# Transposing the normalized x and the attention probabilities by DMA instead of on TensorE, in a fused attention and FFN kernel

## The chip, the cores and the metric

The kernel runs on one NeuronCore of a Trainium2 chip, in one launch. The metric is the device time of the launch in microseconds (us), here the time of that one core. Tensors live in HBM; the core has 128 partitions of SBUF and eight PSUM banks of 128 x 512 float32. TensorE (PE) multiplies, VectorE (DVE), ScalarE (ACT) and GpSimd (POOL) work on whole tiles, and SyncE (SP) issues most of the DMAs. Each engine runs its own list of instructions in order, and the engines wait for each other by semaphores. GpSimd does not read PSUM in this kernel.

## The reference

For 16 batches of 512 tokens x 512 features, float32 in and out (`attn` with 64-wide state and action, causal; FFN with 1408 inner columns and 4-bit weights in groups of 128):

```python
xn = _layernorm(x, axis=-1)
# attention
state = einsum('blh,hr->blr', xn, Ws);  action = einsum('blh,hr->blr', xn, Wa)
q = where(causal, einsum('bir,bjr->bij', state, action) / sqrt(64), -inf)
weights = softmax(q, axis=-1)
s = einsum('bih,ho->bio', einsum('bij,bjh->bih', weights, xn), Wo.T) + bo
# FFN
gate, up = split(einsum('bsh,oh->bso', xn, dequant(gate_up_packed, gate_up_scales)))
y = einsum('bsi,hi->bsh', silu(gate) * up, dequant(down_packed, down_scales))
g = silu(y / sqrt(mean(y * y, -1) + 1e-6))
return x + s * g
```

## The kernel before, in words

All is written out by hand: one list of calls for each engine and for each of two kinds of batch (the first, which also unpacks the weights, and a later one, used 15 times), with a semaphore wait in front of each instruction that needs one. `run_batches` goes over the 16 batches and then once more for what is left over.

To keep float32 accuracy with fp16 matmuls, x, the values, the probabilities and the hidden activations are each held as a high and a low fp16 part. The normalized x of a batch is needed with the features on the partitions (`x16[:, parity, part, k, :]`, four tiles k of 128 features x 512 tokens, double buffered over batches by `parity`).

A later batch has on PE:

- the FFN: 11 steps i of 128 inner columns. `gate(i, k)` and `up(i, k)` are two 512-column matmuls each for k = 0..3 into one of three PSUM banks (`ring`, L376). Between two values of k the bank is multiplied by a ratio of the scales: the gate banks by ACT (L911), the up banks by DVE (L1381). Then `gate_tanh` (ACT), `gate_product` and `hidden` (DVE), `hidden_parts` (POOL, L1753 and L1755), and `down(i, k)`, two matmuls into one of four banks `y` (L401, L402), again scaled between steps (ACT L933, DVE L1415). `tokens_back` turns y back to token layout with float32 transposes (L409).
- the attention: everything in a single PSUM bank, `aux`, in the order of the list `AUX_LATER` (`AUX_FIRST` for the first batch). A slot may begin when the slot before it has been read out (`aux_bank_free`). Kinds of slot: V (values of a token tile, 12 matmuls; read by ACT L956 and DVE L1433), E (scores of query tile n; DVE takes the maximum L1437 and the bias L1441, ACT the exponential L962 into `prob`), F (transposes the n+1 probability blocks, L485; read by ACT L973 and DVE L1447 into `pt_hi` and `pt_lo`), G (probabilities times values, 3(n+1) matmuls; read by DVE L1456), T (transposes one feature tile of the next batch's normalized x, L491; read by ACT L859 and DVE L1249 into `x16`), SA (state and action of the next batch, 12 matmuls; read by ACT L875, L876, L880 and DVE L1347, L1349). `aux_half(index, part)` is one half of slot `index`; for E, F and T, part 0 is the whole.

A transpose here is a float32 matmul of a 128 x 128 block with the identity. F has 1 + 2 + 3 + 4 = 10 of them in each of 16 batches, T has 16 in each of 15 batches.

SP issues the loads and stores, in order: `xn` of the next batch after the last T slot (L248), x again for the final addition (L254), the stores (L258, L261). DVE computes the statistics and the normalization (`next_bn`, `next_stats`, `next_norm`), POOL the inverse deviation (`next_rstd`), the RMS factors (`rms`) and the final addition (`add_x`, L1785).

```python
                    if kind == "T":
                        xt_low(b + 1, 1 - par, n, aux)
```

is DVE's part of a T slot; the matching line on ACT calls `xt_high`.

Of the kernel before, what the change touches and what calls it, by code (L numbers as in the profile page):

```python
# [8 lines left out]
F16 = mybir.dt.float16  # L9
# [10 lines left out]
AUX_FIRST = [("V", 0), ("V", 1), ("E", 0), ("V", 2), ("E", 1), ("X", 6), ("F", 0), ("V", 3), ("X", 7), ("W", 3), ("G", 0),  # L20
             ("F", 1), ("X", 8), ("E", 2), ("G", 1), ("X", 9), ("F", 2), ("W", 4), ("E", 3), ("X", 10), ("G", 2), ("W", 5),
             ("T", 0), ("F", 3), ("T", 1), ("G", 3), ("T", 2), ("T", 3), ("SA", 0)]
AUX_LATER = [("V", 0), ("V", 1), ("E", 0), ("V", 2), ("E", 1), ("F", 0), ("V", 3), ("G", 0), ("F", 1), ("E", 2), ("G", 1),
             ("F", 2), ("E", 3), ("G", 2), ("T", 0), ("F", 3), ("T", 1), ("G", 3), ("T", 2), ("T", 3), ("SA", 0)]


def gated_attention_ffn(nc, x, Ws, Wa, Wo, bo, gu_packed, gu_scales, down_packed, down_scales, out):
# [3 lines left out]
    P = 128  # L31
# [21 lines left out]
    with ctx:  # L53
# [56 lines left out]
        pt_hi = sb("pt_hi", [P, SEQ], F16)  # L110
        pt_lo = sb("pt_lo", [P, SEQ], F16)
# [26 lines left out]
        def ring_of(tile):  # L138
# [11 lines left out]
                     for n in range(2))  # L150
# [33 lines left out]
        ready = {k: sem(f"{k}_ready") for k in ("SA", "V", "E", "F", "G", "T")}  # L184
        action_twice = sem("action_twice")
        sa_hi, sa_lo, vhi_done, vlo_done, max_done, nb_done, exp_done, pthi_done, ptlo_done, rinv_done, att_done = (
            sem(n) for n in ("sa_hi", "sa_lo", "vhi_done", "vlo_done", "max_done", "nb_done", "exp_done", "pthi_done",
                             "ptlo_done", "rinv_done", "att_done"))
        xthi_done, xtlo_done = sem("xthi_done"), sem("xtlo_done")
        sq_done, msq_done, r2_done, r2s_done, ytanh_done, fa_done, fb_done, add_done = (  # L190
# [20 lines left out]
        def aux_slot(index, b, more):  # L211


            slot = aux_list(b)[index]
            return None if slot[0] in ("SA", "T") and not more else slot
# [20 lines left out]
        def _(sp):  # L236
# [7 lines left out]
            def iteration(b, par, work, prev, more):  # L244
                if more:

                    sp.wait_ge(ready["T"], 4 * b + 4)
                    sp.dma_start(xn[:, :, :], x_v[b + 1]).then_inc(xin_loaded, 16)  # L248
                if prev:
                    for t in range(TT):  # L250

                        wait(sp, add_done, 4 * (b - 1) + max(t - 1, 0))
                        sp.wait_ge(wd_done, PAIRS)
                        sp.dma_start(fin[:, 4 + t % 2, :], x_v[b - 1][:, t, :])\  # L254
                          .then_inc(xr_loaded[t % 2], 16)
                        if t >= 1:
                            sp.wait_ge(add_done, 4 * (b - 1) + t)
                            sp.dma_start(out_v[b - 1][:, t - 1, :], fin[:, t - 1, :])\  # L258
                              .then_inc(stored[t - 1], 16)
                    sp.wait_ge(add_done, 4 * (b - 1) + TT)  # L260
                    sp.dma_start(out_v[b - 1][:, TT - 1, :], fin[:, TT - 1, :])\  # L261
                      .then_inc(stored[TT - 1], 16)
# [7 lines left out]
        def _(pe):  # L270
# [69 lines left out]
            def iteration(b, par, work, prev, more):  # L340
                def gate(i, k):
# [12 lines left out]
                    if i == 0:  # L354
                        pe.wait_ge(xtlo_done, 4 * b + k + 1)
# [56 lines left out]
                def aux_bank_free(index):  # L412
# [5 lines left out]
                    if kind == "T":  # L418
                        pe.wait_ge(xtlo_done, 4 * (b + 1) + n + 1)
                    elif kind == "SA" and is_first(b):  # L420
# [3 lines left out]
                    elif kind == "X":  # L424
                        pe.wait_ge(gu_done, n + 1)
                    elif kind == "W":
                        pe.wait_ge(wd_done, n + 1)
                    else:
                        pe.wait_ge({"V": vlo_done, "E": exp_done, "F": ptlo_done, "G": att_done}[kind], 4 * b + n + 1)

                def aux_half(index, part):
# [6 lines left out]
                    if part == 0:  # L438
# [3 lines left out]
                        if kind == "SA":  # L442
                            pe.wait_ge(xtlo_done, 4 * (b + 1) + TT)
                        if kind == "G":
                            pe.wait_ge(ptlo_done, 4 * b + n + 1)
                            if n == 0 or n == 3:
                                pe.wait_ge(vlo_done, 4 * b + n + 1)
                    if kind in ("SA", "V", "G"):
# [9 lines left out]
                        else:  # L458
                            for j in range(n + 1):
                                jj = slice(j * P, (j + 1) * P)  # L460
                                products += [(pt_hi[:, jj], v_hi[:, j, :]), (pt_lo[:, jj], v_hi[:, j, :]),
                                             (pt_hi[:, jj], v_lo[:, j, :])]
# [19 lines left out]
                    elif kind == "F":  # L482
                        pe.wait_ge(exp_done, 4 * b + n + 1)
                        for j in range(n + 1):
                            last = nc.tensor.transpose(aux[:, j * P:(j + 1) * P], prob[:, n % 2, j * P:(j + 1) * P],  # L485
                                                       ident[:, :])
                        last.then_inc(ready[kind], 1)
                    elif kind == "T":
                        pe.wait_ge(xn_done, 4 * (b + 1) + 4)
                        for t in range(TT):  # L490
                            last = nc.tensor.transpose(aux[:, t * P:(t + 1) * P], xn[:, t, n * P:(n + 1) * P],  # L491
# [1359 lines left out]
```

## Time and profile before

| | |
|---|---|
| time of the runs, median of 3 | 1431.63 us (1430.99 to 1433.59) |
| the profiled execution, its own time | 1430.45 us |
| its span, first to last instruction | 1428.7 us |
| granted TensorE clock, mean | 0.994 |
| PE busy | 1366.2 us, 96% |
| DVE, ACT, POOL busy | 1152.3 (81%), 1044.1 (73%), 495.3 us (35%) |
| moved by DMA | 54.32 MB, 38 GB/s on average |

How to read it: busy times are of an engine's own instructions. The ends of matmuls are modelled and a matmul of 512 columns is shown with 380 ns while the next one starts about 216 ns after it, so what a matmul costs is read from the distance of two starts in the timeline, not from its mean duration. "PEld" is the loading of weights, beside PE. Rows of waits name the instruction that waited and the one that ended the wait. Everything below is about an execution of 1430.45 us; the runs' median lies 1.2 us above it.

### The profile page before, as it was taken

Reading aid. Unit: us, or ns where it says so; the run is one execution under the profiler, and the core shown is the slowest. Engines: PE = TensorE matmul, PEld = TensorE weight load, DVE = VectorE, ACT = ScalarE, POOL = GpSimd, SP = SyncE. Lnnn points to the kernel's source line nnn. Section 1 sums busy time; section 2 is a strip of 40 time slices with the busy share of each in tenths; the row PEclk is TensorE's granted clock in tenths of the full one; section 3 lists DMA queues with packets and bytes.
Section 4 is the critical chain, followed back from the end, with each engine's and each line's share of the span. In section 5 each row is a group of like instructions: output and inputs, shape, how many; then the busy total and the mean of one; then the engine's idle time right before and its main releaser. Section 6 shows DMA issues by size and latency. Waiting matters only on the chain. (4 is left out here: it accounts for less than half of the span.)

```text
span 1428.7 us, 19981 instructions
## 1 busy us (share of the span) xinstructions
PE 1366.2 (96%) x6707; PEld 643.9 (45%) x6707; DVE 1152.3 (81%) x1939; ACT 1044.1 (73%) x1884; POOL 495.3 (35%) x720
## 2 busy tenths in 40 slices
PE   3899999999999999999999999999999999999994
PEld 3444444444444444444444444444444444444441
DVE  6886887978779697887978788696877979788685
ACT  3577867868687776877768687786868777686775
POOL 2021342334333233442334434233333333334234
PEclk9999999999999999999999999999999999999998
DMA  4001011020200202011020201102020020201002
GB/s 135 1 1 45 1 38 52 16 74 1 89 1 15 75 1 89 1 48 42 15 75 1 89 1 36 54 16 74 1 81 9 16 74 1 89 1 38 23 16 89
DMA packets 32165, 54.32 MB, mean 38 GB/s; under 512 B 6319, under 2 KB 6842, under 8 KB 32062
## 3 DMA queue, kind: packets, MB, share of 16 engines
q1 hardware_dynamic: 27630, 51.69, 10.8%
q10 hardware_dynamic: 4432, 1.34, 0.4%
q8 instruction: 54, 0.88, 0.3%
q14 instruction: 49, 0.40, 0.1%
HBM read 36.24 MB, written 16.78 MB: 37 GB/s over the span
## 5 line engine op out<-in xcount | busy, mean ns | idle before, releaser
L376 PE MATMUL ring<-x,w_gu 128*128 128x512 f16 x2816 | 739.7, 380 | 12.4 <-DVE ring L1381 3.4
L1381 DVE TENSOR_SCALAR ring<-ring,ratio 128x512 f32<-128x512 f32 x528 | 394.9, 754 | 151.4 <-PE ring L376 149.0
L911 ACT ACTIVATE ring<-ring,ratio 128x512 f32<-128x512 f32 x528 | 349.0, 665 | 136.2 <-PE ring L376 132.1
L376 PEld LDWEIGHTS ring<-x,w_gu 128*128 128x128 f16 x2816 | 253.1, 98 | 335.6 <-DVE ring L1381 52.5
L1753 POOL CAST h_hi<-h 128x512 f16<-128x512 f32 x176 | 113.6, 645 | 725.7 <-DVE h L1404 725.7
L933 ACT ACTIVATE y<-y,ratio_d 128x512 f32<-128x512 f32 x480 | 307.2, 665 | 48.0 <-PE y L402 48.0
L401 PE MATMUL y<-h_hi,wd 128*128 128x512 f16 x704 | 267.1, 379 | 2.8 <-POOL h_lo L1755 2.8
L402 PE MATMUL y<-h_lo,wd 128*128 128x512 f16 x704 | 267.1, 379 | 0.0
L1755 POOL TENSOR_TENSOR h_lo<-h,h_hi 128x512 f16<-128x512 f32 x176 | 211.6, 1202 | 14.1
L466 PE MATMUL aux<-wo_hi,x 128*128 128x512 f16 x512 | 153.1, 381 | 0.2 <-DVE a_lo L1349 0.2
L1390 DVE SCALAR_TENSOR_TENSOR th<-th,ring 128x512 f32<-128x512 f32 x176 | 120.1, 683 | 25.0 <-ACT th L922 24.1
L1404 DVE SCALAR_TENSOR_TENSOR h<-ring,sc_h,th 128x512 f32<-128x512 f32 x176 | 130.8, 743 | 7.7 <-PE ring L376 7.3
L1415 DVE TENSOR_SCALAR y<-y,ratio_d 128x512 f32<-128x512 f32 x160 | 120.2, 751 | 16.1 <-PE y L402 16.1
L922 ACT ACTIVATE th<-ring,sc_tanh 128x512 f32<-128x512 f32 x176 | 120.7, 686 | 5.1 <-PE ring L376 3.2
L401 PEld LDWEIGHTS y<-h_hi,wd 128*128 128x128 f16 x704 | 69.0, 98 | 81.3 <-POOL h_lo L1755 3.5
L402 PEld LDWEIGHTS y<-h_lo,wd 128*128 128x128 f16 x704 | 69.0, 98 | 77.4
L466 PE MATMUL aux<-wo_lo,x 128*128 128x512 f16 x256 | 97.3, 380 | 0.0
L466 PEld LDWEIGHTS aux<-wo_hi,x 128*128 128x128 f16 x512 | 50.1, 98 | 61.7 <-issue 1.1
L956 ACT ACTIVATE v_hi<-aux 128x512 f16<-128x512 f32 x64 | 38.7, 605 | 53.3 <-PE aux L466 53.3
L1785 POOL TENSOR_TENSOR fin<-fin 128x512 f32<-128x512 f32 x60 | 75.2, 1264 | 0.0
L1478 DVE SCALAR_TENSOR_TENSOR fin<-fin,r2s,att 128x512 f32<-128x512 f32 x64 | 53.0, 829 | 21.0 <-ACT fin L991 20.8
L466 PE MATMUL aux<-v_hi,pt_hi 128*128 128x512 f16 x160 | 60.7, 379 | 0.0
(150 smaller groups left out, 1470.7 us busy)
## 6 DMA issues: line engine op xcount, KB each, us to landing
fin<-in_L_attn_x_dram SPq DMA_DIRECT2D x64, 256.0 KB, 3.0
out_dram<-fin SPq DMA_DIRECT2D x64, 256.0 KB, 2.1
xn<-in_L_attn_x_dram SPq DMA_DIRECT2D x15, 1024.0 KB, 5.8
xn<-in_L_attn_x_dram SPq DMA_DIRECT2D x4, 256.0 KB, 5.5
att<-in_L_attn_Wo_dram SPq DMA_DIRECT2D x1, 1024.0 KB, 9.3
fin<-_ffn_gate_up_packed_dram ACTq DMA_DIRECT2D x2, 352.0 KB, 4.9
fin<-n_L_ffn_down_packed_dram ACTq DMA_DIRECT2D x1, 352.0 KB, 10.1
bias<-in_L_attn_bo_dram SPq DMA_DIRECT2D x1, 256.0 KB, 9.8
```

What stands on the lines that cost most here:

```text
L376: last = nc.tensor.matmul(bank[:, :], w_gu[:, k, o:o + P], x16[:, parity, part, k, :], start=(k == 0 and part == 0), stop=(part == 1), ski ...
L401: nc.tensor.matmul(y[k][:, :], w, h_hi[:, hs, :], start=(ii == 0), stop=False, skip_group_check=True)
L402: nc.tensor.matmul(y[k][:, :], w, h_lo[:, hs, :], start=False, stop=True, skip_group_check=True)\
L466: last = nc.tensor.matmul(aux[:, :], lhs, rhs, start=(m == 0), stop=(m == count - 1))
L911: nc.scalar.activation(bank[:, :], bank[:, :], ACT.Copy, scale=ratio[:, G % STEPS, k:k + 1])\
L922: nc.scalar.activation(th[:, G % 2, :], ring_of(2 * G)[:, :], ACT.Tanh, scale=sc_tanh[:, n:n + 1])\
L933: nc.scalar.activation(y[k][:, :], y[k][:, :], ACT.Copy, scale=ratio_d[:, k, ii:ii + 1])\
L1381: nc.vector.tensor_scalar(bank[:, :], bank[:, :], ratio[:, n, k:k + 1], None, ALU.mult)\
L1390: nc.vector.scalar_tensor_tensor(th[:, G % 2, :], th[:, G % 2, :], 1.0, ring_of(2 * G)[:, :], ALU.add, ALU.mult).then_inc(gated_done, 1)
L1404: nc.vector.scalar_tensor_tensor(h32[:, G % 2, :], ring_of(2 * G + 1)[:, :], sc_h[:, n:n + 1], th[:, G % 2, :], ALU.mult, ALU.mult).then_i ...
L1415: nc.vector.tensor_scalar(y[k][:, :], y[k][:, :], ratio_d[:, k, ii:ii + 1], None, ALU.mult)\
L1755: nc.gpsimd.tensor_tensor(h_lo[:, s, :], h32[:, G % 2, :], h_hi[:, s, :], ALU.subtract).then_inc(hlo_done, 1)
```

## The change

1. The slots F and T leave the `aux` lists, with their ten and sixteen float32 transposes a batch, `pt_hi` and `pt_lo` and their readers on ACT and DVE. The very first batch's x is still transposed on PE (L286).
2. x: ACT (`x_high`) and DVE (`x_low`) now make the two fp16 parts in token layout, from `xn` in SBUF into `x_parts`, one token tile t after another; SP's `turn_x(t)` transposes both parts of the tile in one DMA, 128 x 1024 fp16 within SBUF, into `x16`. PE waits for `x_turned` before the SA slot and the next batch's first gate.
3. Probabilities: POOL (`prob_parts`) makes the two parts from `prob` in SBUF, a cast and a subtraction of (n+1) x 128 columns each; SP's `turn_p(n)` transposes them in one DMA, 128 x 256(n+1) fp16, into `pt`, double buffered. Slot G(n) waits for `p_turned`, and E(n)'s exponential for `plo_done` of tile n-2.
4. SP's list is written out: loads, stores and transposes in one order. The next batch's `xn` load waits for the last `x_low` and stands first in a batch, behind all four stores of the batch before.
5. Every engine's call lists are new, for both kinds of batch.

The diff, cut to its core; of the call lists only SP's for a later batch is shown:

```diff
-AUX_LATER = [("V", 0), ("V", 1), ("E", 0), ("V", 2), ("E", 1), ("F", 0), ("V", 3), ("G", 0), ("F", 1), ("E", 2), ("G", 1),
-             ("F", 2), ("E", 3), ("G", 2), ("T", 0), ("F", 3), ("T", 1), ("G", 3), ("T", 2), ("T", 3), ("SA", 0)]
+AUX_LATER = [("V", 0), ("V", 1), ("E", 0), ("V", 2), ("E", 1), ("V", 3), ("G", 0), ("E", 2), ("G", 1), ("E", 3), ("G", 2),
+             ("G", 3), ("SA", 0)]
...
+        x_parts = sb("x_parts", [P, TT, 2, HID], F16)
+        p_parts = sb("p_parts", [P, 2, 2 * SEQ], F16)
+        pt = sb("pt", [P, 2, 2 * SEQ], F16)
...
+                def load_next():
+                    if more:
+                        if is_first(b):
+                            sp.wait_ge(ready["T"], KT)
+                        else:
+                            sp.wait_ge(xlo_done, 4 * b)
+                        sp.dma_start(xn[:, :, :], x_v[b + 1]).then_inc(xin_loaded, 16)
+
+                def load_x(t):
+
+                    wait(sp, add_done, 4 * (b - 1) + max(t - 1, 0))
+                    sp.wait_ge(wd_done, PAIRS)
+                    sp.dma_start(fin[:, 4 + t % 2, :], x_v[b - 1][:, t, :]).then_inc(xr_loaded[t % 2], 16)
+
+                def store(t):
+                    sp.wait_ge(add_done, 4 * (b - 1) + t + 1)
+                    sp.dma_start(out_v[b - 1][:, t, :], fin[:, t, :]).then_inc(stored[t], 16)
+
+                def turn_x(t):
+
+                    if not more:
+                        return
+                    G = STEPS * b - 1
+                    if t == 0 and G >= 0:
+                        sp.wait_ge(gate_done[G % 2], 4 * (G // 2) + 4)
+                        sp.wait_ge(up_done[G % 2], 4 * (G // 2) + 4)
+                        sp.wait_ge(ready["V"], 4 * b)
+                    sp.wait_ge(xlo_done, 4 * b + t + 1)
+                    dst = x16[:, 1 - par, :, :, t * P:(t + 1) * P].rearrange("p a k n -> p (a k) n")
+                    sp.dma_start_transpose(dst, x_parts[:, t, :, :].rearrange("p a h -> p (a h)"))\
+                      .then_inc(x_turned[t], 16)
+
+                def turn_p(n):
+                    cols = (n + 1) * P
+                    sp.wait_ge(plo_done, 4 * b + n + 1)
+                    wait(sp, ready["G"], 4 * b + n - 1)
+                    dst = pt[:, n % 2, 0:2 * cols].rearrange("p (m i) -> p m i", i=P)
+                    sp.dma_start_transpose(dst, p_parts[:, n % 2, 0:2 * cols]).then_inc(p_turned[n % 2], 16)
+
...
+                load_next()
+                turn_p(0)
+                load_x(0)
+                turn_p(1)
+                load_x(1)
+                turn_p(2)
+                turn_x(0)
+                turn_p(3)
+                store(1)
+                load_x(2)
+                turn_x(1)
+                load_x(3)
+                turn_x(2)
+                turn_x(3)
+                store(2)
+                store(0)
+                store(3)
...
                         if kind == "SA":
-                            pe.wait_ge(xtlo_done, 4 * (b + 1) + TT)
+                            for t in range(TT):
+                                pe.wait_ge(x_turned[t], 16 * (b + 1))
                         if kind == "G":
-                            pe.wait_ge(ptlo_done, 4 * b + n + 1)
+                            pe.wait_ge(p_turned[n % 2], 16 * (2 * b + n // 2 + 1))
...
+                def x_high(t):
+
+                    if not more:
+                        return
+                    act.wait_ge(xn_done, 4 * (b + 1) + t + 1)
+                    wait(act, x_turned[t], 16 * b)
+                    nc.scalar.activation(x_parts[:, t, 0, :], xn[:, t, :], ACT.Copy, scale=XSCALE).then_inc(xhi_done, 1)
...
+                def x_low(t):
+                    if not more:
+                        return
+                    dve.wait_ge(xhi_done, 4 * b + t + 1)
+                    nc.vector.scalar_tensor_tensor(x_parts[:, t, 1, :], xn[:, t, :], XSCALE, x_parts[:, t, 0, :],
+                                                   ALU.mult, ALU.subtract).then_inc(xlo_done, 1)
...
+                def prob_parts(n):
+
+                    cols = (n + 1) * P
+                    src, dst = prob[:, n % 2, 0:cols], p_parts[:, n % 2, :]
+                    pool.wait_ge(exp_done, 4 * b + n + 1)
+                    wait(pool, p_turned[n % 2], 16 * (2 * b + n // 2))
+                    nc.gpsimd.tensor_copy(dst[:, 0:cols], src).then_inc(phi_done, 1)
+                    pool.wait_ge(phi_done, 4 * b + n + 1)
+                    nc.gpsimd.tensor_tensor(dst[:, cols:2 * cols], src, dst[:, 0:cols], ALU.subtract)\
+                        .then_inc(plo_done, 1)
```

PE, a later batch. Before, the stretch behind slot G(2) with the slots T(0) and F(3): `aux<-ident,xn` is T(0), `aux<-ident,prob` is F(3), `ring` are gate and up, `y` is down.

```order
L376 MATMUL ring<-x,w_gu 128x512 [waits up_scaled1]
L376 MATMUL ring<-x,w_gu 128x512
L491 MATMUL aux<-ident,xn 128x128 [waits xn_done,att_done]
L491 MATMUL aux<-ident,xn 128x128 x3
L401 MATMUL y<-h_hi,wd 128x512 [waits y_scaled0,hlo_done]
L402 MATMUL y<-h_lo,wd 128x512
L376 MATMUL ring<-x,w_gu 128x512 [waits gated_done]
L376 MATMUL ring<-x,w_gu 128x512
L376 MATMUL ring<-x,w_gu 128x512 [waits up_scaled1]
L376 MATMUL ring<-x,w_gu 128x512
L485 MATMUL aux<-ident,prob 128x128 [waits exp_done,xtlo_done]
L485 MATMUL aux<-ident,prob 128x128 x3
```

The change, the end of the stretch between slot E(3) and slot G(3), of which G(3)'s first half is the last four rows. Between the last matmul of E(3) and G(3) stand 49 matmuls of 512 columns: the nine of G(2) and 20 calls of gate, up and down.

```order
L463 MATMUL y<-h_hi,wd 128x512 [waits y_scaled3]
L464 MATMUL y<-h_lo,wd 128x512
L438 MATMUL ring<-x,w_gu 128x512 [waits gate_scaled1]
L438 MATMUL ring<-x,w_gu 128x512
L438 MATMUL ring<-x,w_gu 128x512 [waits h_done]
L438 MATMUL ring<-x,w_gu 128x512
L438 MATMUL ring<-x,w_gu 128x512 [waits up_scaled1]
L438 MATMUL ring<-x,w_gu 128x512
L527 MATMUL aux<-v_hi,pt 128x512 [waits vlo_done,p_turned1,att_done]
L527 MATMUL aux<-v_hi,pt 128x512
L527 MATMUL aux<-v_lo,pt 128x512
L527 MATMUL aux<-v_hi,pt 128x512 x2
```

T and F are gone from PE, and G(3) now waits for a DMA, `p_turned1`. The other distances of which the prediction speaks, counted in the call lists of a later batch: from the end of `up(9, 0)` to the SA slot 34 matmuls; between two slots of `aux`, four calls (8 matmuls) from V(1) to E(0), from E(0) to V(2) and from G(0) to E(2), where before the first two had five and nine calls. DVE's `x_low(3)` stands right behind `up_scale(9, 0)`, POOL's `prob_parts(3)` behind `hidden_parts(5)`, and DVE's `next_bn(0)`, the first reader of the loaded `xn`, behind `up_scale(0, 0)` and its part of V(0).

SP, one later batch. Before:

```order
L248 DMA xn<-in_L_attn_x_dram 128x4x512 [waits T_ready]
L254 DMA fin<-in_L_attn_x_dram 128x512 [waits wd_done,add_done] x2
L258 DMA out_dram<-fin 128x512 [waits add_done]
L254 DMA fin<-in_L_attn_x_dram 128x512 [waits wd_done,add_done]
L258 DMA out_dram<-fin 128x512 [waits add_done]
L254 DMA fin<-in_L_attn_x_dram 128x512 [waits wd_done,add_done]
L258 DMA out_dram<-fin 128x512 [waits add_done]
L261 DMA out_dram<-fin 128x512 [waits add_done]
```

The change, from the second load of x for the addition (`pt` is `turn_p`, `x` is `turn_x`) to the next batch's load of `xn`:

```order
L285 DMA_TRANSPOSE pt<-p_parts 128x6x128 [waits G_ready,plo_done]
L277 DMA_TRANSPOSE x<-x_parts 128x8x128 [waits V_ready,xlo_done,up_done1,gate_done1]
L285 DMA_TRANSPOSE pt<-p_parts 128x8x128 [waits G_ready,plo_done]
L264 DMA out_dram<-fin 128x512 [waits add_done]
L260 DMA fin<-in_L_attn_x_dram 128x512 [waits wd_done,add_done]
L277 DMA_TRANSPOSE x<-x_parts 128x8x128 [waits xlo_done]
L260 DMA fin<-in_L_attn_x_dram 128x512 [waits wd_done,add_done]
L277 DMA_TRANSPOSE x<-x_parts 128x8x128 [waits xlo_done] x2
L264 DMA out_dram<-fin 128x512 [waits add_done] x3
L254 DMA xn<-in_L_attn_x_dram 128x4x512 [waits xlo_done]
```

Eight transposes a batch have joined SP's list, and the load of `xn` has gone behind the last three stores.

## Rows read from the trace of the kernel before

**Rows 1.** The page's parts 1 and 2: busy time, and PE and its clock in 40 slices

```profile
PE 1366.2 (96%) x6707; PEld 643.9 (45%) x6707; DVE 1152.3 (81%) x1939; ACT 1044.1 (73%) x1884; POOL 495.3 (35%) x720
...
PE   3899999999999999999999999999999999999994
...
PEclk9999999999999999999999999999999999999998
```

**Rows 2.** Windows, a later batch: busy PE, PEld, DVE, ACT, POOL; clock; DMA share, GB/s

```profile
629.40:714.40 85.00, 83.95 (x410) 39.29 (x408) 69.48 (x117) 63.63 (x117) 30.77 (x44) 1.00 0.11 38
```

**Rows 3.** Groups by line: busy us, mean ns, idle before; the transposes that go

```profile
L491 PE MATMUL aux<-ident,xn 128*128 128x128 f32 x240 | 36.9, 276 | 9.5 <-DVE att L1456 9.4
...
L485 PE MATMUL aux<-ident,prob 128*128 128x128 f32 x160 | 28.8, 278 | 1.7
```

**Rows 4.** Timeline of PE: start, length, line, count, idle time before

```profile
614.14 0.66 PE L491 MATMUL aux<-ident,xn 128*128 128x128 f32 x4 [0.67 <-DVE att L1456]
614.63 0.38 PE L401 MATMUL y<-h_hi,wd 128*128 128x512 f16 x1
614.85 0.38 PE L402 MATMUL y<-h_lo,wd 128*128 128x512 f16 x1
615.06 1.03 PE L376 MATMUL ring<-x,w_gu 128*128 128x512 f16 x4
616.21 0.66 PE L485 MATMUL aux<-ident,prob 128*128 128x128 f32 x4
...
633.18 0.60 PE L491 MATMUL aux<-ident,xn 128*128 128x128 f32 x4
633.62 0.38 PE L401 MATMUL y<-h_hi,wd 128*128 128x512 f16 x1
```

**Rows 5.** Waits: total us, times, longest

```profile
PEld aux L485 <- DVE x L1249: 8.8, 15, 0.6
```

**Rows 6.** Groups by line and form: POOL's pair and addition, the readers of V

```profile
L1755 POOL TENSOR_TENSOR h_lo<-h,h_hi 128x512 f16<-128x512 f32 x176 | 211.6, 1202 | 14.1
...
L1753 POOL CAST h_hi<-h 128x512 f16<-128x512 f32 x176 | 113.6, 645 | 725.7 <-DVE h L1404 725.7
...
L1785 POOL TENSOR_TENSOR fin<-fin 128x512 f32<-128x512 f32 x60 | 75.2, 1264 | 0.0
...
L1433 DVE SCALAR_TENSOR_TENSOR v_lo<-aux,v_hi 128x512 f16<-128x512 f32 x64 | 44.0, 687 | 14.0 <-ACT v_hi L956 13.7
...
L956 ACT ACTIVATE v_hi<-aux 128x512 f16<-128x512 f32 x64 | 38.7, 605 | 53.3 <-PE aux L466 53.3
```

**Rows 7.** Groups by line and form: the chain behind slot E(3), and DVE's scaling

```profile
L1381 DVE TENSOR_SCALAR ring<-ring,ratio 128x512 f32<-128x512 f32 x528 | 394.9, 754 | 151.4 <-PE ring L376 149.0
...
L1441 DVE TENSOR_SCALAR nbias<-smax,q_minus 128x1 f32<-128x1 f32 x64 | 13.7, 214 | 2.3
...
L962 ACT ACTIVATION_READ_ACCUMULATOR prob<-aux,nbias,q_scale 128x1 f32 x64 | 12.8, 200 | 0.0
...
L962 ACT ACTIVATE prob<-aux,nbias,q_scale 128x512 f32<-128x512 f32 x16 | 12.3, 772 | 0.7 <-DVE nbias L1441 0.7
...
L1437 DVE TENSOR_REDUCE smax<-aux 128x1 f32<-128x512 f32 x16 | 11.1, 692 | 3.5 <-PE aux L480 3.5
```

**Rows 8.** DMA queues and issues: size, us from issue to landing

```profile
q10 hardware_dynamic: 4432, 1.34, 0.4%
...
fin<-in_L_attn_x_dram SPq DMA_DIRECT2D x64, 256.0 KB, 3.0
...
xn<-in_L_attn_x_dram SPq DMA_DIRECT2D x15, 1024.0 KB, 5.8
...
prob<-in_L_attn_Ws_dram ACTq DMA_DIRECT2D x1, 128.0 KB, 10.3
```

**Rows 9.** Groups by line: the nearest operations to x_low and x_high

```profile
L1486 DVE SCALAR_TENSOR_TENSOR fin<-fin 128x512 f32<-128x512 f32 x64 | 43.6, 681 | 0.1
...
L985 ACT ACTIVATE junk<-fin 128x512 bf16<-128x512 f32 x64 | 40.8, 637 | 0.1
```

More of the change, by code:

```diff
@@ L214, in aux_slot @@
             slot = aux_list(b)[index]
-            return None if slot[0] in ("SA", "T") and not more else slot
+            return None if slot[0] == "SA" and not more else slot
         def h_slot(G):
@@ new lines, in turn_p @@
+                def turn_p(n):
[4 more added lines that the diff above has]
+                    sp.dma_start_transpose(dst, p_parts[:, n % 2, 0:2 * cols]).then_inc(p_turned[n % 2], 16)
+                if not work:
+                    for t in range(TT + 1):
+                        if t < TT:
+                            load_x(t)
+                        if t:
+                            store(t - 1)
+                    return
@@ L562, in iteration @@
[L562 to L572 removed]
+                    up(3, 0)
+                    gate(4, 0)
+                    aux_half(9, 0)
+                    gate(3, 2)
+                    down(1, 2)
@@ new lines, in iteration @@
+                    up(8, 0)
+                    gate(9, 0)
+                    down(5, 2)
+                    down(5, 3)
+                    gate(8, 3)
+                    up(8, 1)
+                    down(6, 0)
+                    gate(9, 1)
+                    down(6, 1)
+                    down(6, 2)
+                    up(8, 2)
+                    gate(9, 2)
+                    down(6, 3)
+                    aux_half(18, 0)
+                    up(8, 3)
+                    down(7, 0)
@@ new lines, in iteration @@
+                    up_scale(8, 1)
+                    up_scale(8, 2)
+                    gate_product(8)
+                    x_low(0)
+                    hidden(8)
+                    up_scale(9, 0)
+                    gate_product(9)
+                    down_scale(6, 3)
+                    x_low(1)
+                    x_low(2)
+                    x_low(3)
+                    up_scale(9, 1)
+                    aux_read(19)
+                    down_scale(7, 3)
+                    up_scale(9, 2)
@@ L1622, in iteration @@
+                aux_read(2)
+                next_bn(2)
+                hidden(0)
+                down_scale(-1, 3)
+                up_scale(1, 0)
+                next_bn(3)
+                up_scale(1, 1)
                 aux_read(3)
-                next_bn(2)
+                next_stats()
+                gate_product(1)
+                up_scale(1, 2)
                 aux_read(4)
+                next_norm(0)
                 up_scale(2, 0)
                 hidden(1)
-                next_bn(3)
```

1023 lines of the change are left out of this document (462 added, 561 removed).

## The prediction

> **What bounds the kernel now.** I read the page's busy times and slices first: PE is busy 96% of the span, at nine tenths or more in every slice but the first and the last, at a clock of nine tenths or more [rows 1]. Then one later batch in the windows: of 85.00 us PE is busy 83.95, DVE 69.48, ACT 63.63, POOL 30.77, the clock at 1.00 [rows 2]. So PE is the bound by a wide margin, and what a PE instruction costs is the distance to the next start. In the timeline two matmuls of 512 columns lie between 614.63 and 615.06, 0.216 us each; four transposes lie between 633.18 and 633.62, 0.11 us each, though their mean duration reads 276 ns [rows 3, 4]. The groups give the counts: 240 transposes of x, 160 of probabilities [rows 3].
>
> **What PE loses.** 400 transposes x 0.11 = **44.0 us**. All of it is on the path, since PE hardly waits.
>
> **What PE no longer waits for.** In front of T(0) PE sat idle 0.67 us [rows 4], because `aux` was still being read by DVE for G(2); over 14 batches that is 9.4 us [rows 3]. F(3) came too early behind T(0): four ring matmuls from 615.06 would leave PE free at 615.92, F(3) starts at 616.21, so 0.29 us [rows 4]; the waits list has it 15 times, with 8.8 us on the weight load, which counts the load's normal gaps too [rows 5]. I take 15 x 0.29 = 4.4. Together **13.8 us**. In the changed list G(3) comes 15 matmuls (3.2 us) behind G(2), so this wait has no heir there.
>
> **What is added, and its cover.**
> - POOL: 1280 columns of cast and of subtraction a batch. By the 512-column pair, 645 + 1202 ns [rows 6], that is 2.5 x 1.85 = 4.6 us a batch, on 30.77 of 85. I cost it at nothing: POOL waited 725.7 us in total for h [rows 6]. If it delays `hidden_parts`, the next `down` is late.
> - DVE: `x_low` replaces a reader of PSUM; nearest row 681 ns [rows 9]. The reader of F goes. DVE comes to about 67.5 of 81 us, 83%. ACT: `x_high`, nearest row 637 ns [rows 9], with its F reader gone too. Both nothing.
> - The load of `xn` now waits on SP behind the last three stores. The last `add_x` ends about where the batch does (`hidden(9)` at 76.6 us of PE's list, then POOL 1.85 and twice 1.26 [rows 6]); the load lands 5.8 us after issue [rows 8], at about 6.6 us of the next batch. `next_bn(0)` stands behind DVE's part of V(0), at about 7.9. Cover 1.3 us, and PE needs DVE's next scaling only another 2 us later. Nothing, but thin.
> - SP: eight transposes a batch, from SBUF to SBUF. Four x transposes of 256 KB, and 64 to 256 KB for the probabilities. What matters is when they land. The trace has none, so I bound it.
>
> **How late may they land?** Two are tight. *p3*: 49 matmuls stand between E(3) and G(3), 49 x 0.216 = 10.6 us. In that time run the maximum 0.692, the bias 0.214, the exponential 0.772 + 0.200 [rows 7], and on POOL 0.645 + 1.202 [rows 6], together 3.7. For six handovers and an engine that is busy when asked I take 0.9. That leaves **6.0 us** for the DMA. *x3*: 34 matmuls from the end of `up(9, 0)` to SA are 7.3 us; less the scaling 0.754 [rows 7], `x_low` 0.68 [rows 9] and handovers 0.2 leaves **5.7 us**. Behind a late p3 waits all of PE; behind a late x3 too, since SA is in PE's list. p2 has about 11 us (exponential behind `down(2, 1)`, G(2) 14 us later), p0 and p1 more.
>
> **The landing time.** From below: 256 KB from HBM lands in 3.0 us, 1 MB in 5.8 [rows 8]. From above: 128 KB in 256-byte pieces took 10.3 us at the cold start [rows 8]. Packets: that queue's 4432 held its 16 engines 0.4% of 1428.7 us [rows 8], 20.6 ns each. If a 256 KB transpose moves as 1024 pieces of 256 bytes, that is 1024 x 20.6 / 16 = 1.3 us plus a fixed part below 3.0: about 4. If it is cut into 8192 pieces of 32 bytes at the same price each, 10.5 us plus the fixed part. I take about **4.5 us**, nearest to the 3.0-us row, because both sides are the core's own memory in rows of 256 bytes, and the 10.3-us row was issued into a busy start. Then neither deadline is missed, and PE pays nothing.
>
> A rule of the Trainium skill speaks against the change: the page "VectorE: DVE Perf Modes", section "The three transpose paths", gives the DMA crossbar 1309 ns for a 128 x 128 block of bf16 and TensorE 390 ns, and its rules say to use TensorE where PSUM will do. By the row TensorE's block costs PE 0.11 us, less than the page's figure. Were the DMA's price paid per block, eight in one transpose, p3 and x3 would take 10.5 us by that page, and the sum would be about 1521.
>
> **New handovers.** With T and F gone the slots of `aux` stand closer at the head of a batch. V(1) to E(0) has 8 matmuls, 1.73 us; the readers take 0.605 + 0.687 = 1.29 [rows 6], plus the tail of the last matmul (0.38 long against 0.216 [rows 4]) and three handovers, about 1.65 with both engines free. E(0) to V(2) is as close. These will sometimes miss. From below 0; from above three such places at T(0)'s 0.67 us in 15 batches, 30 us. I take 0.5 us a batch, nearer the low end since the readers just fit: **+7.5 us**.
>
> **Sum.** 1430.5 - 44.0 - 13.8 + 7.5 = 1380.2 us for the profiled execution; the median lies 1.2 us above it, **1381.4 us**. A later batch goes from 85.0 to about 81.6.
>
> **The rivals.**
> - *Slower: the transposes land late.* At 10.3 us, p3 misses by 4.3 and x3 by 4.6, and PE stands 8.9 us in each of 15 batches: 1381.4 + 133.5 = **1515 us**. For it: small pieces, the cold row; a price paid for each of the eight 128-blocks of a transpose would end as high. Against: the 3.0-us row, and light DMA traffic. The two waits add up, because work between them can't be pulled forward on PE. The gain of 50.2 us is used up at 50.2 / 15 = 3.35 us a batch, that is at a landing time of about 5.85 + 1.7 = 7.5 us. Chance 0.17.
> - *Between: landing in 5.9 to 7.5 us.* 1381 to 1431, in the middle 1406. Chance 0.12.
> - *Handovers and rings.* Three slots a batch stall as T(0) did: 1381.4 - 7.5 + 30 = **1404 us**. For it: the denser lists, DVE at 83%, thin cover of `next_bn`. Against: the rings get the same engines as before with less other work. Chance 0.12.
> - *The stalls come to nothing net:* transposes go but DMA and new waits together eat just the gain, so that the time stays within 0.2%: 1431.6. It needs the landing time to hit 7.4 to 7.6, or several mishaps. Chance 0.04.
> - That the transposes don't leave PE is excluded by PE's list, 400 fewer.
>
> **Numbers.** Forecast 0.55, its own range 1368 to 1396: below, no new handover waits and some fewer ring waits (1374 and 6 less); above, twice to three times the allowance. Two in ten may be left out; the late case at 1515 has 0.17 and the edge of the forecast about 0.03, so the range ends at 1430, where the middle case ends, and begins at 1367. A measurement of this kernel can tell about 0.2% (2.9 us) from no change. Faster by more than that: 0.55 + 0.12 + 0.12 = 0.79, less 0.01 for the upper end of the middle case, 0.78. Within: 0.04. Slower: 0.17 and that 0.01, 0.18.
>
> **What would show it.** Right: 6307 matmuls on PE in place of 6707; the distance between two batches' `state` reads near 81.6 us; transposes landing in 3 to 6 us; PE waits by DMA on `pt` and `x` near zero; in front of E(0) and V(2) a few tenths. Wrong: a wait of PE on a DMA in front of G(3) or SA of over 1 us in each batch (the landing time was mis-sized), DVE's statistics waiting for `xn` by over 3 us (the load's place), or a batch above 83 us with no DMA wait (rings or handovers).

## The result, and the profile after

The changed kernel takes **1367.89 us** (median of 4 runs, 1367.58 to 1368.16) beside 1432.11 us for the kernel before on the same chip (1430.99 to 1433.59): ratio **0.9551**, 95% interval 0.9534 to 0.9567. That is 64.2 us less, where 50.2 were forecast.

The page after, parts 1 to 3, and one part of its DMA issues (KB each, us from issue to landing):

```profile
PE 1309.8 (96%) x6307; PEld 608.7 (45%) x6307; DVE 1124.2 (82%) x1875; ACT 1026.1 (75%) x1820; POOL 593.2 (43%) x848
...
DMA packets 138529, 80.48 MB, mean 59 GB/s; under 512 B 112687, under 2 KB 113210, under 8 KB 138430
...
q1 hardware_dynamic: 133998, 77.92, 22.2%
...
xn<-in_L_attn_x_dram SPq DMA_DIRECT2D x15, 1024.0 KB, 5.5
...
pt<-p_parts SPq DMA_TRANSPOSE x64, 2.8
x<-x_parts SPq DMA_TRANSPOSE x60, 3.1
```

PE has 400 matmuls fewer than in [rows 1] and is still busy 96% of a shorter span: it is still the bound. The transposes land in 2.8 and 3.1 us. The windows, one later batch from one read of `state` to the next (columns as in [rows 2]), and on the timeline of ACT the first such read and the last:

```profile
532.30:613.20 80.90, 80.46 (x384) 37.16 (x383) 67.63 (x112) 62.65 (x113) 37.03 (x53) 1.00 0.24 61
```

```profile
127.91 0.59 ACT L908 ACTIVATE state<-aux 64x512 fp32r<-64x512 f32 x1 [2.31 <-PE aux L527]
...
1260.34 0.59 ACT L908 ACTIVATE state<-aux 64x512 fp32r<-64x512 f32 x1 [0.69 <-PE aux L527]
```

Fourteen batches lie between the two: (1260.34 - 127.91) / 14 = 80.89 us each, against 85.00 in [rows 2]. The batch lost 26 transposes, 2.9 us by the 0.11 of [rows 4], and PE's idle time in it went from 1.05 us (85.00 - 83.95) to 0.44 (80.90 - 80.46). The other 0.6 us stood between starts where the modelled end of the matmul before hides the gap, as the 0.29 us in front of F(3) in [rows 4].

The waits of PE after (us in total, times, longest):

```profile
PE ring L438 <- DVE ring L1406: 11.6, 37, 1.3
...
PE aux L539 <- DVE v_lo L1456: 1.2, 1, 1.2
PE aux L527 <- DMA x<-x_parts: 1.0, 1, 1.0
```

For one of the new DMAs PE waited once, 1.0 us in the whole launch. The first row has grown; in the kernel before it was

```profile
PE ring L376 <- DVE ring L1381: 3.4, 5, 2.2
```

Now the deadlines. The timeline of SP (issues, with the time SP is held), then of ACT (the exponential of E(2)), then of POOL, then of PE:

```profile
503.66 1.75 SPq L285 DMA_TRANSPOSE pt<-p_parts  x1
505.58 1.23 SPq L277 DMA_TRANSPOSE x<-x_parts  x1
508.80 1.23 SPq L285 DMA_TRANSPOSE pt<-p_parts  x1
...
516.39 8.11 SPq L277 DMA_TRANSPOSE x<-x_parts  x2
...
534.82 0.46 SPq L254 DMA_DIRECT2D xn<-in_L_attn_x_dram  x1
```

```profile
493.68 0.67 ACT L992 ACTIVATE prob<-aux,nbias,q_scale 128x384 f32<-128x384 f32 x1
494.24 0.20 ACT L992 ACTIVATION_READ_ACCUMULATOR prob<-aux,nbias,q_scale 128x1 f32 x1
```

```profile
498.44 0.86 POOL L1770 CAST h_hi<-h 128x512 f16<-128x512 f32 x1 [1.36 <-DVE h L1429]
499.38 1.16 POOL L1772 TENSOR_TENSOR h_lo<-h,h_hi 128x512 f16<-128x512 f32 x1
500.49 0.19 POOL L1794 TENSOR_TENSOR msq<-ssq,const 128x1 f32<-128x1 f32 x1
...
501.65 0.54 POOL L1805 TENSOR_TENSOR r2s<-r,unscale 128x1 f32<-128x1 f32 x1
502.13 0.50 POOL L1781 CAST p_parts<-prob 128x384 f16<-128x384 f32 x1
502.72 0.92 POOL L1783 TENSOR_TENSOR p_parts<-prob,p_parts 128x384 f16<-128x384 f32 x1
```

```profile
507.22 0.59 PE L527 MATMUL aux<-v_hi,pt 128*128 128x512 f16 x2
...
514.36 0.59 PE L527 MATMUL aux<-v_hi,pt 128*128 128x512 f16 x2
...
529.03 0.59 PE L527 MATMUL aux<-x,wsa_hi 128*128 128x512 f16 x2
```

p3 is issued at 508.80 and G(3) starts at 514.36: 5.56 us, 6.0 were predicted; it lands in 3.0, so 2.6 are spare. x3 has 5.7 us, as predicted: the second of the two transposes in the row at 516.39 ends SP's hold at 524.50 and takes 1.23 us, so it is issued at 523.3, and SA starts at 529.0; 2.6 are spare. But p2 is issued at 503.66 and G(2) starts at 507.22: **3.56 us**, where the prediction had "about 11". POOL shows why. The exponential is done at 494.4, 12.8 us ahead of G(2), but `prob_parts(2)` stands behind `add_x`, `hidden_parts` and the four operations of `rms`, and starts only at 502.13. About 0.5 us is all that was spare there. The load of `xn`, issued at 534.82, lands 5.5 us later; its first reader starts at 542.14: 1.8 us of cover, 1.3 predicted.

### The profile page after: what moved, and what is told of

It is laid out like the page before. It is cut to its first block and busy times, and to the rows that moved or that the text cites. A ratio compares the mean times of both kernels' runs of the same rounds, so it can differ in the third digit from the quotient of the medians.

```text
span 1366.0 us, 19311 instructions
## 1 busy us (share of the span) xinstructions
PE 1309.8 (96%) x6307; PEld 608.7 (45%) x6307; DVE 1124.2 (82%) x1875; ACT 1026.1 (75%) x1820; POOL 593.2 (43%) x848
## 2 busy tenths in 40 slices
DMA packets 138529, 80.48 MB, mean 59 GB/s; under 512 B 112687, under 2 KB 113210, under 8 KB 138430
## 5 line engine op out<-in xcount | busy, mean ns | idle before, releaser
L438 PE MATMUL ring<-x,w_gu 128*128 128x512 f16 x2816 | 735.4, 380 | 15.6 <-DVE ring L1406 11.6
L438 PEld LDWEIGHTS ring<-x,w_gu 128*128 128x128 f16 x2816 | 258.9, 98 | 349.9 <-DVE ring L1406 51.9
L1770 POOL CAST h_hi<-h 128x512 f16<-128x512 f32 x176 | 122.7, 697 | 587.1 <-DVE h L1429 587.1
L1772 POOL TENSOR_TENSOR h_lo<-h,h_hi 128x512 f16<-128x512 f32 x176 | 208.0, 1182 | 14.1
L1456 DVE SCALAR_TENSOR_TENSOR v_lo<-aux,v_hi 128x512 f16<-128x512 f32 x64 | 44.2, 690 | 63.5 <-ACT v_hi L986 63.4
L527 PE MATMUL aux<-v_hi,pt 128*128 128x512 f16 x320 | 95.5, 379 | 0.0
L527 PEld LDWEIGHTS aux<-wo_hi,x 128*128 128x128 f16 x512 | 50.2, 98 | 61.4 <-DVE v_lo L1456 2.8
L1503 DVE SCALAR_TENSOR_TENSOR fin<-fin,r2s,att 128x512 f32<-128x512 f32 x64 | 67.0, 1047 | 4.1 <-ACT fin L1024 3.7
```

Of the source, the lines that this page charges most:

```text
L438: last = nc.tensor.matmul(bank[:, :], w_gu[:, k, o:o + P], x16[:, parity, part, k, :], start=(k == 0 and part == 0), stop=(part == 1), ski ...
L527: last = nc.tensor.matmul(aux[:, :], lhs, rhs, start=(m == 0), stop=(m == count - 1))
L1770: nc.gpsimd.tensor_copy(h_hi[:, s, :], h32[:, G % 2, :]).then_inc(hhi_done, 1)
L1772: nc.gpsimd.tensor_tensor(h_lo[:, s, :], h32[:, G % 2, :], h_hi[:, s, :], ALU.subtract).then_inc(hlo_done, 1)
```

## The experiments

Twelve kernels ran, each beside the kernel before on the same chip (its medians 1431.7 to 1432.3 us). The lines of a few are shifted by what was added to them. In `pe_back` PE makes 400 more transposes, of the identity, whose results are overwritten; in the kernels named "late" SP writes a spare tile that nobody reads. The others compute what the reference does.

### What the transposes cost PE

`pe_back`: the changed kernel, with PE's 400 transposes back in front of G and SA.

```diff
+                        for j in range(16 if kind == "SA" else n + 1 if kind == "G" else 0):
+                            nc.tensor.transpose(aux[:, j % 4 * P:(j % 4 + 1) * P], ident[:, :], ident[:, :])
```

> The changed kernel with 400 float32 transposes of the identity put back on PE, in the aux bank right before slots G (n+1 each) and SA (16 each); their result is overwritten, all else as changed. Theory A (PE is full, the change pays by PE time): each costs its 0.11 us, so 1367.9 + 44 = 1412 us, still some 20 us below before, which is what the waits of slots T and F on the aux bank cost. Rival B (the new call lists made the gain, PE has room): under 15 us more, below 1383. Rival C (the aux waits were worth nothing): 1412 as A, but only if before's lists cost the other 20 us elsewhere, which this run alone can't tell.

Measured: 1410.04 us (1406.91 to 1411.65), ratio 0.9844 [0.9829, 0.9859]. That is 42.2 us over the changed kernel, 0.105 us for each transpose. The term of 44.0 stands. (PE's waits for DVE at the ring banks fell from 11.6 to 8.6 us in total, so the 42.2 is net of some 3 us.) It also shows that the other 22 us of the gain are not the transposes': with all 400 on PE this kernel is still 21.9 us faster than the one before.

### How late the transposes may land

`x3_late2` and `p3_late2`: two spare transposes, each awaited, on SP ahead of `turn_x(3)` or `turn_p(3)` in the later batches; `both_late2` has both, `x3_late1` one ahead of `turn_x(3)`, `p2_late1` one ahead of `turn_p(2)`.

```diff
+                def hold(times, src):
+                    for _ in range(times):
+                        sp.dma_start_transpose(spare[:, :].rearrange("p (m i) -> p m i", i=P), src)\
+                          .then_inc(spare_done, 16)
+                        held[0] += 1
+                        sp.wait_ge(spare_done, 16 * held[0])
```

> The changed kernel with two transposes into a spare tile ahead of turn_x(3) in each of 14 later batches, each landed before the next is issued, so that the real one goes out about 6.3 us later. By the changed trace it is issued 5.7 us before slot SA and lands in 3.1, so it has 2.6 us to spare. Theory A: PE stands 6.3 - 2.6 = 3.7 us in each of 14 batches, 52 us, 1420 us. Rival D (the plan has more slack than the one batch shows, or later waits shrink by as much): under 15 us more.

> The same delay ahead of turn_p(3), in 15 later batches. It is issued 5.6 us before slot G(3) and lands in 3.0, 2.6 us to spare. Theory A: 15 x 3.7 = 55 us more, 1423 us. Rival D: under 15 us more. If what SP holds back behind it (a store, a load of x, turn_x(1)) matters too, more than 70 us.

Measured: 1449.36 us, ratio 1.0124 [1.0109, 1.0139], and 1459.18 us, ratio 1.0191 [1.0176, 1.0207]. That is 81.5 and 91.3 us over the changed kernel, 1.6 times what was expected. The waits have the expected size. `x3_late2`'s wait, then its timeline of PE and its windows around one of them:

```profile
PE aux L542 <- DMA x<-x_parts: 50.7, 15, 3.9
```

```profile
554.40 1.01 PE L542 MATMUL aux<-x,wsa_hi 128*128 128x512 f16 x2 [3.48 <-DMA x<-x_parts]
...
560.33 0.60 PE L453 MATMUL ring<-x,w_gu 128*128 128x512 f16 x2
```

```profile
550.00:552.00 2.00, 0.92 (x5) 0.20 (x2) 2.00 (x4) 1.08 (x3) 0.16 (x1) 1.00 0.32 59
552.00:554.00 2.00, 0.00 (x0) 0.00 (x0) 1.10 (x2) 0.20 (x1) 1.92 (x3) 0.87 0.68 131
554.00:560.00 6.00, 5.60 (x14) 1.99 (x15) 0.00 (x0) 0.66 (x1) 2.12 (x2) 0.50 0.72 228
560.00:562.00 2.00, 2.00 (x10) 0.84 (x9) 0.93 (x2) 1.36 (x3) 0.00 (x0) 0.92 0.70 238
```

The column behind POOL's is the granted clock. PE stands 3.48 us, and the clock is at 0.50, the 1.2 GHz level, for the next 6 us: the pair of matmuls at 554.40 is shown with 1.01 us, the one at 560.33 with 0.60. So PE pays for the stand and then again for the slow stretch. This batch is among the worst: over the 6 us behind the stand the clock averages between 0.50 and 0.76 in the 14 batches. In `p3_late2` it is the same, with 3.65 us in front of G(3) and a mean clock of 0.968. Its 91.3 us lie above the 70 from which on the expectation would have blamed what SP holds back behind the transpose. The waits speak against that: 56.5 us in front of G(3), and PE's waits for DVE at the ring banks are 11.6 us (37 times), as in the changed kernel.

> The changed kernel with one spare transpose ahead of turn_x(3), 3.1 us later, against 2.6 us to spare. Theory A: 14 x 0.5 = 7 us of waiting, and if a short wait does not pull the granted clock down, no more: 1375 us. Rival F (every miss costs the clock as the 3.5-us waits did, 2.2 us on top): 14 x 2.7 = 38 us, 1406 us.

Measured: 1380.02 us, ratio 0.9634 [0.962, 0.9649], 12.1 us over the changed kernel, where 7 were expected. The wait totals 8.8 us over 15 times, 7.8 more than in the changed kernel. Two things make up most of the difference. A stand is counted from the modelled end of the matmul before, 0.16 us after the next one could have started (380 against 216 ns), which is 2.3 us in 14 batches. And one of the stands lasted 2.0 us, and the clock was slow behind it. The 6 us behind that stand, and behind one of 0.37 us:

```profile
778.23:784.23 6.00, 6.00 (x20) 2.35 (x21) 0.79 (x2) 1.67 (x3) 3.16 (x3) 0.72 0.52 153
861.28:867.28 6.00, 6.00 (x28) 2.74 (x29) 3.98 (x7) 4.05 (x7) 4.20 (x4) 1.00 0.26 95
```

Eight matmuls fewer in the same time are 1.7 us. So 7.8 + 2.3 + 1.7 = 11.8 of the 12.1 us are accounted for. The other 13 stands, of 0.36 to 0.84 us, left the clock at 1.00: they cost their own length and no more, where a stand of 3.5 us cost 1.6 times its length.

> Both delays of 6.3 us at once. The prediction held that the two waits add up. Theory A with what the single runs showed: 81 + 91 = 172 us more, 1540 us. Rival G (the first wait gives the other engines time, so the second is shorter): under 130 us more, below 1500 us.

Measured: 1523.43 us, ratio 1.0638 [1.062, 1.0656], 155.5 us over the changed kernel, against 172.8 for the two apart. The two waits do add up: PE stands 57.0 us in front of G(3) and 50.8 in front of SA, against 56.5 and 50.7 when each was alone. The time is a tenth less than the sum of the two costs, so the shortfall is not in the waits but in what follows them: over the 6 us behind its 29 stands the clock averages 0.72 to 0.77 in 26 cases and 1.00 in three, and never the 0.50 to 0.55 that the two single runs have in 11 of their 29.

> One spare transpose ahead of turn_p(2) in 15 later batches, so that it goes out about 3.1 us later. Read from the changed trace it is issued 3.6 us before slot G(2) and lands in 3.0, 0.5 us to spare. Theory A as the trace reads: 15 x 2.6 = 39 us more, 1407 us. By the prediction's own count (11 us to spare for p2) nothing would be lost: 1368 us.

Measured: 1406.69 us, ratio 0.9827 [0.9811, 0.9843], 38.8 over the changed kernel. Its waits on PE:

```profile
PE aux L542 <- DMA pt<-p_parts: 29.4, 15, 2.4
```

Of the 38.8 us, 29.4 are these waits and 2.5 the 0.16 us that each shown wait leaves out. Behind three of the 15 stands the clock was slow, 1.7 us each; behind the others it was not, though most were as long. The 6 us behind a stand of 2.00 us and behind one of 1.97:

```profile
517.15:523.15 6.00, 6.00 (x28) 2.65 (x29) 3.55 (x6) 2.98 (x5) 0.66 (x1) 1.00 0.95 168
600.12:606.12 6.00, 6.00 (x20) 2.35 (x21) 1.87 (x3) 1.31 (x3) 0.00 (x0) 0.72 0.71 165
```

One more landing of 3 us ahead of p2 is not hidden: 29.4 / 15 = 2.0 us a batch, so p2 is the tightest of the transposes, as the timeline after has it, and not the loosest of the three, as the prediction had it.

### What PE no longer waits for

`before_spread`: the kernel before, with T(0) and F(3) each one call later in PE's list, behind `down(5, 0)` and `gate(7, 3)`.

> The kernel before with two calls of PE's list for a later batch moved: T(0) behind down(5, 0) instead of in front of it, F(3) behind gate(7, 3). Theory A (the waits on the aux bank in front of T(0), 0.67 us, and F(3), 0.29 us, were a loss of their own): 0.43 of the first and all of the second go, 15 x 0.7 = 10 us less, 1422 us. Rival E (ring waits take their place, PE only waits elsewhere): 1432 us.

Measured: 1435.8 us, ratio 1.0024 [1.0014, 1.0034]. No gain, a small loss. The wait in front of T(0) shrank from 9.4 to 3.2 us in total and the one in front of F(3) went, and the waits at the ring banks grew (the kernel before had 3.4 and 2.1 us there):

```profile
PE ring L376 <- DVE ring L1381: 6.1, 19, 2.2
PE ring L376 <- DVE th L1390: 6.0, 16, 2.0
```

The wait did not belong to the slot. DVE is behind with its work in that stretch (in the kernel before it is busy 19.43 of the 20 us from 515 to 535, with T(0) at about 529), and PE meets it at one place or the next.

`x_only`: the kernel before, with x transposed by DMA as in the change and F still on PE. SP has a list with the x transposes in it; the other engines keep the old order.

```diff
-             ("F", 2), ("E", 3), ("G", 2), ("T", 0), ("F", 3), ("T", 1), ("G", 3), ("T", 2), ("T", 3), ("SA", 0)]
+             ("F", 2), ("E", 3), ("G", 2), ("N", 0), ("F", 3), ("N", 1), ("G", 3), ("N", 2), ("N", 3), ("SA", 0)]
```

(N does nothing on PE; `x_high` and `x_low` stand where ACT and DVE read the T slots.)

> The kernel before with one part of the change alone: x's parts made in token layout and transposed by DMA, slots T gone, everything else (slots F on PE, every call list but for the places of the four x parts) as before. Theory A: 240 transposes at 0.11 us are 26.4 us, and the waits in front of T(0) and F(3), 13.8 us, go with the T slots: 1432 - 40 = 1392 us. Rival B (the gain needs the new call lists): above 1410 us, with new waits on the rings or on x.

Measured: 1445.19 us, ratio 1.0085 [1.0069, 1.0102]: 240 transposes off PE, 26 us by the row, and 13 us slower. One batch of it in the windows, and PE's timeline where T(0) used to stand:

```profile
532.30:618.06 85.76, 82.94 (x393) 37.22 (x392) 69.99 (x117) 63.41 (x117) 31.46 (x44) 1.00 0.18 50
```

```profile
535.28 0.61 PE L421 MATMUL ring<-x,w_gu 128*128 128x512 f16 x2 [1.07 <-DVE ring L1424]
535.73 0.60 PE L529 MATMUL aux<-ident,prob 128*128 128x128 f32 x4
```

PE is idle 2.82 us of the batch, 1.05 in [rows 2]. Its waits at the ring banks, which were 3.4 and 2.1 us:

```profile
PE ring L421 <- DVE ring L1424: 29.2, 48, 2.2
PE ring L421 <- DVE th L1433: 12.4, 15, 2.0
```

With T gone PE comes to the next ring bank sooner, and DVE has not scaled it yet. In the old order the new parts alone cost more than they save.

Why is DVE behind? One guess was that its instructions on SBUF run slowly beside POOL's. In the kernel before, DVE's and POOL's timelines:

```profile
522.60 0.54 DVE L1243 TENSOR_SCALAR xn<-xn,mv,rstd 128x512 f32<-128x512 f32 x1
...
524.38 1.84 DVE L1243 TENSOR_SCALAR xn<-xn,mv,rstd 128x512 f32<-128x512 f32 x2
```

```profile
524.56 1.37 POOL L1755 TENSOR_TENSOR h_lo<-h,h_hi 128x512 f16<-128x512 f32 x1
```

The norm takes 0.54 us alone; of the pair at 524.38 the second started inside POOL's subtraction and took 1.38 (it ended at 526.2, as POOL did at 525.9). Two kernels test that, each moving one call on DVE, `next_norm(3)` or `gated_half(1)`, two calls later:

```diff
                 next_norm(2)
-                next_norm(3)
                 up_scale(6, 1)
                 gate_product(6)
+                next_norm(3)
```

> The kernel before with one call of DVE's list for a later batch moved: next_norm(3) behind gate_product(6). In the trace of before it starts while POOL's two-input h_lo runs and takes 1.38 us instead of 0.54, DVE is busy 9.84 and 9.68 of 10 us in that stretch, and the next thing that is late is the read of G(2), for which T(0) waits 0.67 us. Theory H (T(0)'s wait is DVE's backlog, of which this clash is the most): 15 x 0.8 = 12 us less, 1420 us. Theory A as first held (the aux bank's handover is the cause, DVE reads at once): no change, 1432 us.

Measured: 1428.34 us, ratio 0.9974 [0.9964, 0.9983]. The norm's mean went from 728 to 544 ns and the wait in front of T(0) from 9.4 to 5.8 us in total. So the clash was part of that wait, a third or so, and worth 4 us, not the 12 expected.

```diff
                 aux_read(7)
-                gated_half(1)
                 up_scale(4, 1)
                 gate_product(4)
+                gated_half(1)
```

> The changed kernel with one call of DVE's list moved: gated_half(1) behind up_scale(4, 1) and gate_product(4). In the changed trace it starts at 492.14 while POOL's addition runs (492.06 to 493.33) and takes 1.74 us instead of 0.75; PE then waits twice for the rings, 0.41 and 0.34 us a batch. Theory H (a DVE instruction with two SBUF inputs stands while POOL's runs, and PE pays): 15 x 0.75 = 11 us less, 1357 us. Rival I (PE's waits there come from the order of its own calls): 1368 us.

Measured: **1356.59 us** (1356.4 to 1356.72), ratio 0.9472 [0.9459, 0.9485]. It is the fastest of all, 75.7 us under the kernel before and 11.3 under the change. The group of that line, in the changed kernel and then in this one:

```profile
L1503 DVE SCALAR_TENSOR_TENSOR fin<-fin,r2s,att 128x512 f32<-128x512 f32 x64 | 67.0, 1047 | 4.1 <-ACT fin L1024 3.7
```

```profile
L1503 DVE SCALAR_TENSOR_TENSOR fin<-fin,r2s,att 128x512 f32<-128x512 f32 x64 | 52.1, 814 | 4.1 <-ACT fin L1024 3.7
```

DVE saves 14.9 us of work, PE's waits for DVE's ring scaling go from 11.6 us (37 times) to 4.9 (7 times), and 11.3 us of it reach the end.

Two more kernels put `x_only`'s list in another order, to keep its SBUF instructions clear of POOL's.

> x_only with DVE's list spread: next_norm(3) as in before_norm, x_low(0) behind gate_product(7), x_low(2) behind up_scale(8, 2), x_low(3) and gated(3) behind gate_product(9). x_only waited 2.5 us a batch more than before, on rings that DVE scaled late. Theory H (the order on DVE, not the DMA, took the gain): the waits shrink by 1.5 to 3 us a batch, 1400 to 1422 us. Rival J (x by DMA without the probabilities costs more than it saves in any order): above 1435 us.

> The kernel x_only (the kernel before, its x parts transposed by DMA alone, F on PE) with VectorE's list arranged so that the x_low pieces and the gated_half pieces stand clear of GpSimd's two-input instructions: next_norm(3) behind gate_product(6); x_low(0) behind up_scale(8,0); x_low(1) in front of hidden(7); gated_half(3) and x_low(2) behind up_scale(8,2); x_low(3) in front of hidden(8); gated(3) behind up_scale(9,1). Theory H (the order on VectorE took the gain of x_only): 1402 to 1425 us, under the kernel before. Rival J (x by DMA alone costs VectorE more than it saves PE in any order tried, since the backlog only moves): above 1435 us.

Measured: 1457.43 us, ratio 1.0177 [1.0163, 1.0191], and 1470.81 us, ratio 1.0278 [1.0249, 1.0307]. Both are slower than `x_only`. The first says little on the clash, since it did not remove it: DVE is busy 1171.9 us there, 13.3 more than in `x_only`, and PE's waits for its scaling are 56.0 us. In the second DVE is busy 1150.0 us, 8.6 less than in `x_only`, so the clashes did become fewer, but PE's waits (these are the top two) grew, against the theory that the clash took the gain:

```profile
PE ring L421 <- DVE ring L1424: 36.4, 49, 2.2
PE ring L421 <- DVE h L1447: 22.5, 29, 0.9
```

The second line is new at that size (0.8 us in `x_only`): `hidden(7)` and `hidden(8)`, which free the ring banks, had gone behind `x_low` pieces and `gated_half(3)`. Here the time at which DVE served each bank counted for more than its total work. Whether any order makes x by DMA alone pay stays open: three were tried, and all three lost.

## Why the prediction was right or wrong

- **What bounds the kernel: right.** PE before and after, 96%.
- **What PE loses: right.** 44.0 forecast, 42.2 measured by `pe_back`.
- **The landing time: right in its place, a little long.** 4.5 us taken, 3.1 measured for 256 KB. It was nearest to the 3.0-us load of the same size, as argued. The page's packets fit 256-byte pieces: 60 transposes of 256 KB and 64 of 64 to 256 KB are 26.2 MB more (80.48 against 54.32), which at 256 bytes is 102,400 packets, and the packets under 512 bytes rose from 6319 to 112,687, by 106,368. The Trainium skill's page "VectorE: DVE Perf Modes", section "The three transpose paths", has 1309 ns for one 128 x 128 block. Eight blocks in one transpose landed in 3.1 us here, not in the 10.5 us that eight times this figure would give (an estimate from it), so the price does not add up over the blocks of one DMA, and that rival was wrong here.
- **The deadlines: p3 and x3 right** (6.0 against 5.56, 5.7 against 5.7), **p2 wrong**: "p2 has about 11 us" counted from the exponential to G(2) and left out POOL's queue, where `add_x`, `hidden_parts` and `rms` stand ahead. 3.56 us were left. It cost nothing, since the DMA needs 3.0, and that was luck: by the 4.5 us of the prediction p2 would have been about 0.9 us late in each batch.
- **Cover of the `xn` load: right**, 1.8 us against 1.3.
- **The new work on POOL, ACT and DVE at nothing: right for the pieces themselves, not for where they put the others.** `x_low` took 683 ns (681 taken), `x_high` 635 (637). But in the new order DVE's `gated_half(1)` runs beside POOL's addition; the mean of that line rose from 829 to 1047 ns, and `after_move` shows that this clash cost 11.3 us. The prediction had no term for it.
- **What PE no longer waits for, 13.8 with no heir, and new handovers, +7.5: the steps that failed.** Together they gave 6.3 us of gain, and `pe_back` shows 21.9. The first had nearly the right size for a wrong reason. Read from start to start, the gaps on PE in front of T(0) and F(3) were 11.9 and 3.9 us in the launch before, 15.8 together, and they are gone. But T(0)'s wait was not the slot's own, it was DVE's lateness; moved or removed in the old lists, it comes back at the ring banks (`before_spread`, `x_only`). So what made it go must, by elimination, be the rewritten lists. The second named the wrong place. At the head of a batch the only such wait on PE is 1.2 us, once, and the weight load of E's first matmul waits 4.0 us for `v_lo` in total. What grew instead are PE's waits for DVE's scaling at the ring banks, from 3.4 to 11.6 us, and one call moved in `after_move` takes 6.7 of that away. That this growth of 8.2 is near the 7.5 is luck. The starts of PE's first and last matmul lie about 20 us closer together in `pe_back` than in the kernel before, with as many matmuls between them. 15.8 of that are the gaps at T(0) and F(3); the other 4 or so are the balance of many short gaps, some longer and more of them shorter, and were not taken apart.
- **The late rival's price: too low.** It counted a late transpose once; PE pays it up to 1.6 times by the clock. In `both_late2` each transpose lands about 9.3 us behind its issue time in the changed kernel (two spares and its own), and 15 x (3.7 + 3.6) = 110 us of lateness cost 155.5. By that ratio the rival's 133.5 us would cost 189, so that a landing time of 10.3 us would give about 1570, not 1515 (an estimate), with p2, which would be late as well, still left out.
- The time lies 13.5 us under the forecast. It is 0.9 us inside the low end of the range of 1367 to 1430 and just under the forecast's own range, which began at 1368, so the range held with some luck: the two failed terms are 15.6 us off together, and the transposes 1.8 the other way.

## What to carry to other kernels

A wait that the trace names at one slot may be the lateness of the engine that ends it; before its removal is counted as gain, look at whether that engine has any slack in the stretch, and who meets it next. The deadline of a DMA starts where its producer's queue lets it be issued, so read that queue's order too, for each transfer and not for the tightest by PE's list alone. A stand of PE of 3.5 us was paid again in clock nearly every time, one of 2 us sometimes, one of half a microsecond never.

## What the runs showed of the hardware that was not expected

- **DVE held by POOL.** In the changed kernel, on DVE's and POOL's timelines:

```profile
492.14 1.74 DVE L1503 SCALAR_TENSOR_TENSOR fin<-fin,r2s,att 128x512 f32<-128x512 f32 x1
```

```profile
492.06 1.27 POOL L1813 TENSOR_TENSOR fin<-fin 128x512 f32<-128x512 f32 x1
```

  DVE's operation started 0.08 us behind POOL's and took 1.74 us, 0.99 more than the 0.75 us that is the median of its line. POOL's had 1.19 us left at that time. In the kernel before, the norm that started with 1.10 us of POOL's subtraction left took 0.84 us more than its 0.54. So DVE seems to wait for nearly all that is left of POOL's instruction (the spans on POOL are rough). DVE's scaling of the ring banks, which reads PSUM, was not longer beside POOL: medians of 0.76 us for those that began inside a two-input instruction of POOL, 0.75 for the others. The Trainium skill's "GPSIMD Engine Reference", section "Key points", says that GpSimd shares its SBUF interfaces with VectorE, with contention for instructions in a 2-port mode or with two SBUF inputs. L1503 has two, and the trace agrees. The norm of L1243 reads one SBUF tile and was held too (1.38 against 0.54); whether it ran in such a mode no run here shows.
- **The clock after a stand**: after 3.4 to 4.8 us without a matmul it averaged 0.50 to 0.78 over the next 6 us in all but three of the 58 cases of `x3_late2`, `p3_late2` and `both_late2`; after 1.6 to 2.4 us it was 0.72 in four of the 16 cases (one in `x3_late1`, three in `p2_late1`) and 1.00 in the others; after 0.36 to 0.84 us it was always 1.00.
- **A transpose holds SP for about 1.2 us at issue** (1.23 in most rows above, 1.75 once), a direct load or store mostly 0.33 to 0.58. With eight a batch that is 10 us of SP's time; it was free.
